# Graph attention: order of the first head's sums, early scores, and two query tiles kept on the chip

## What was changed

The score rows of heads 0 and 1 are fetched during the stage in front, into a place that lasts through both stages. Head 0 has seven mask groups instead of three, and is summed a source at a time into all 16 query tiles; the later heads are summed a source at a time into four query tiles. Query tiles 0 and 1 stay in SBUF for the nucleus steps, and the others are stored in four parts as they come.

```diff
 class Gat:
+        self.s1b = [room.take(f"s1b{u}", [P, N], F32) for u in range(2)]
...
 def lower_slope_sums(nc, k, gat, s1_rows, values):
         @block.sync
+            for h in range(2):
+                sp.dma_start(gat.s1b[h][:], s1_rows[h, :].partition_broadcast(P)).then_inc(s1_in, 16)
             sp.wait_ge(split, UNITS)
...
 def attention_heads(nc, k, gat, s1_rows, values):
-    OWN = 5
-    CUTS = (OWN, 11, NT)
+    OWN = ((0, 2, 5, 7), *((0, 5),) * (HEADS - 1))
+    REST = ((7, 9, 11, 13, NT), *((5, 11, NT),) * (HEADS - 1))
...
+            for g in range(VBUFS):
+                load_values(g)
+            for h in range(2, HEADS):
+                sp.wait_ge(by_vector, owned(h - 1))
+                sp.wait_ge(compared, rested(h - 1))
                 sp.dma_start(s1b[h % 2][:], s1_rows[h, :].partition_broadcast(P)).then_inc(s1_in[h % 2], 16)
...
         @block.vector
+            for n in range(len(OWN[0]) - 1):
+                compare_own(0, n)
+                mask_own(0, n)
+            for n in range(len(REST[0]) - 1):
+                mask_rest(0, n)
+            for h in range(1, HEADS):
+                if h >= 2:
+                    add_parts(h - 2, NQ - 1)
+                    dve.wait_ge(s1_in[h % 2], 16 * (h // 2))
+                compare_own(h, 0)
+                add_parts(h - 1, 0)
+                mask_own(h, 0)
+                add_parts(h - 1, 1)
+                mask_rest(h, 0)
+                add_parts(h - 1, 2)
+                mask_rest(h, 1)
...
         @block.tensor
+            def source(h, i, j):
+                q = i // QT
+                return nc.tensor.matmul(
+                    ps[q][:, i % QT // 2, (i % 2) * PARTS * BOTH:(i % 2 + 1) * PARTS * BOTH],
+                    B[h % 2][:, j, i * P:(i + 1) * P], V[h % VBUFS][:, j, :],
+                    start=j == 0 and i % 2 == 0, stop=j == NT - 1 and i % 2 == 1)
             for h in range(HEADS):
                 pe.wait_ge(V_in[h % VBUFS], 16 * (h // VBUFS + 1))
+                if h == 0:
+                    for j in range(NT):
+                        mask_there(h, j)
+                        for i in range(NT):
+                            last = source(h, i, j)
+                    last.then_inc(summed, NQ)
+                    continue
                 for q in range(NQ):
-                    if h:
-                        pe.wait_ge(added, (h - 1) * NQ + q + 1)
-                    for i in range(QT):
-                        for j in range(NT):
-                            if q == 0 and i == 0 and j in (0, *CUTS[:-1]):
-                                pe.wait_ge(masked, h * len(CUTS) + (0, *CUTS[:-1]).index(j) + 1)
-                            last = nc.tensor.matmul(...)
+                    pe.wait_ge(added, (h - 1) * NQ + q + 1)
+                    for j in range(NT):
+                        if q == 0:
+                            mask_there(h, j)
+                        for i in range(q * QT, (q + 1) * QT):
+                            last = source(h, i, j)
                     last.then_inc(summed, 1)
...
 def logit_factors(...):
+            def store_queries(a, b):
+                sp.wait_ge(q2_ready, b)
+                cols = slice(max(a, SLOTS) * P, b * P)
+                sp.dma_start(q_rows[:, cols], q2[:, cols].bitcast(F32)).then_inc(q2_out, 16)
             for t in range(NT):
+                if t > 1 and t % 4 == 1:
+                    store_queries(t - 4, t)
-            sp.wait_ge(q2_ready, NT)
-            sp.dma_start(q_rows, q2[:].bitcast(F32)).then_inc(q2_out, 16)
-            sp.wait_ge(q2_out, 16)
+            store_queries(NT - 3, NT)
+            sp.wait_ge(q2_out, 4 * 16)
...
         @block.vector
+                q = k.qT[t][:] if t < SLOTS else q2[:, at]
...
 def first_nucleus_step(...) and second_nucleus_step(...):
-    qT = [room.take(f"n0_qT{u}", [P, P], F32R) for u in range(SLOTS)]
+    qT = k.qT
-            for t in range(2 * SLOTS):
+            for t in range(SLOTS, 2 * SLOTS):
                 load_q(t)
             def logits(t):
-                pe.wait_ge(qT_in[t % SLOTS], 16 * (t // SLOTS + 1))
+                if t >= SLOTS:
+                    pe.wait_ge(qT_in[t % SLOTS], 16 * (t // SLOTS))
```

More of the change, by code:

```diff
@@ L393, in _, with lower_slope_sums @@
             ch.link(nc.vector.tensor_tensor(k.dinv[:], root[:], pos[:], ALU.mult))
-def lower_slope_sums(nc, k, gat, values):
+def lower_slope_sums(nc, k, gat, s1_rows, values):
     AT_ONCE = 4
@@ L413, in lower_slope_sums @@
     stored = nc.alloc_semaphore("lo_stored")
+    s1_in = nc.alloc_semaphore("lo_s1_in")
     with ExitStack() as ctx:
@@ L434, in _ @@
                 sp.dma_start(values[h], V[:, h, :, :, :]).then_inc(stored, 16)
+            sp.wait_ge(s1_in, 2 * 16)
             sp.wait_ge(stored, 16 * HEADS)
@@ L517, in attention_heads @@
     V = [room.take(f"hd_V{v}", [P, NT, PARTS * BOTH], BF16) for v in range(VBUFS)]
-    s1b = [room.take(f"hd_s1b{v}", [P, N], F32) for v in range(2)]
+    s1b = gat.s1b
     sums = room.take("hd_sums", [P, NT, BOTH], F32)
@@ L528, in attention_heads, with owned, rested @@
     pool_steps = nc.alloc_semaphore("hd_pool_steps")
+    def owned(h):
+        return sum(len(OWN[g]) - 1 for g in range(h))
+    def rested(h):
+        return sum(len(REST[g]) - 1 for g in range(h))
     with ExitStack() as ctx:
@@ L538, in load_values @@
                 sp.dma_start(V[h % VBUFS][:], values[h].rearrange("p j a n -> p j (a n)")).then_inc(V_in[h % VBUFS], 16)
[L540 to L543, removed]
+            for g in range(VBUFS):
[3 more added lines that the diff above has]
+                sp.wait_ge(compared, rested(h - 1))
                 sp.dma_start(s1b[h % 2][:], s1_rows[h, :].partition_broadcast(P)).then_inc(s1_in[h % 2], 16)
[L545 to L548, removed]
+                if h + VBUFS - 2 < HEADS:
                     load_values(h + VBUFS - 2)
@@ L566, in add_parts, with compare_own @@
                     AX.X, ALU.add).then_inc(added, 1)
[L568 to L572, removed]
+            def compare_own(h, n):
+                a, b = OWN[h][n:n + 2]
+                for j in range(a, b):
                     last = nc.vector.tensor_scalar(B[h % 2][:, j, :], s1b[h % 2][:], gat.minus_s2[:, j, h:h + 1], None,
@@ L575, in _, with mask_own, mask_rest @@
                 last.then_inc(by_vector, 1)
[L576 to L584, removed]
+            def mask_own(h, n):
+                dve.wait_ge(by_vector, owned(h) + n + 1)
+                mask(h, *OWN[h][n:n + 2]).then_inc(masked, 1)
+            def mask_rest(h, n):
+                dve.wait_ge(compared, rested(h) + n + 1)
+                mask(h, *REST[h][n:n + 2]).then_inc(masked, 1)
+            for n in range(len(OWN[0]) - 1):
[14 more added lines that the diff above has]
+                mask_rest(h, 1)
             add_parts(HEADS - 2, NQ - 1)
@@ L590, in _, with mask_there @@
         def _(pe):
+            def mask_there(h, j):
+                starts = (*OWN[h][:-1], *REST[h][:-1])
+                if j in starts:
+                    pe.wait_ge(masked, owned(h) + rested(h) + starts.index(j) + 1)
+            def source(h, i, j):
[4 more added lines that the diff above has]
+                    start=j == 0 and i % 2 == 0, stop=j == NT - 1 and i % 2 == 1)
             for h in range(HEADS):
                 pe.wait_ge(V_in[h % VBUFS], 16 * (h // VBUFS + 1))
-                for q in range(NQ):
-                    if h:
-                        pe.wait_ge(added, (h - 1) * NQ + q + 1)
-                    for i in range(QT):
-                        for j in range(NT):
-                            if q == 0 and i == 0 and j in (0, *CUTS[:-1]):
-                                pe.wait_ge(masked, h * len(CUTS) + (0, *CUTS[:-1]).index(j) + 1)
[L600 to L603, removed]
+                if h == 0:
[5 more added lines that the diff above has]
+                    continue
+                for q in range(NQ):
+                    pe.wait_ge(added, (h - 1) * NQ + q + 1)
[4 more added lines that the diff above has]
+                            last = source(h, i, j)
                     last.then_inc(summed, 1)
@@ L608, in _ @@
             for h in range(HEADS):
-                act.wait_ge(s1_in[h % 2], 16 * (h // 2 + 1))
                 if h >= 2:
+                    act.wait_ge(s1_in[h % 2], 16 * (h // 2))
                     act.wait_ge(summed, (h - 1) * NQ)
-                for a, b in zip(CUTS, CUTS[1:]):
+                for a, b in zip(REST[h], REST[h][1:]):
                     for j in range(a, b):
@@ L1181, in _ @@
                 dve.wait_ge(q2_summed, t + 1)
-                ch.link(copied_by_vector(nc, q2[:, at], psR[:, 0:P]))
-                nc.vector.tensor_tensor(q2[DA:P, at], psR[DA:P, 0:P], q2[DA:P, at].bitcast(F32),
-                                        ALU.subtract).then_inc(q2_ready, 1)
+                q = k.qT[t][:] if t < SLOTS else q2[:, at]
```

(14 more changed lines are left out.)

## What the kernel has to compute

```python
# layer 0: attention with 16 heads over the adjacency
scores = leaky_relu(score1[:, :, None] + score2[:, None, :], 0.2) + (1.0 - adj)[None] * MASK_VAL
attn   = softmax(scores, axis=-1)
hidden = einsum('hij,jhd->ihd', attn, seq)
...
# layer 2: two steps, each with a nucleus (top-p) softmax of the logits
for s in range(2):
    Q = Xa @ W1;  K = Xa @ W3
    logits = Q @ W2 @ K.T
    A  = softmax(logits kept up to a mass of 0.9)
    Xf = R @ Xf;  Xa = A @ Xa
    Z  = Z + (Xf @ U1s[s] + Xa @ U2s[s])
```

## Baseline

| | |
|---|---|
| median of 3 runs | 2680.32 us (2678.54 to 2683.79) |
| the profiled execution | 2683.34 us, its span 2681.6 us |
| TensorE busy | 2367.3 us (88%) |
| VectorE busy | 1689.3 us (63%) |
| ScalarE busy | 1238.6 us (46%) |
| mean granted TensorE clock | 0.944 |

### Its profile

The page is one execution under the profiler, slowest core; times in us unless marked ns, Lnnn a source line. Parts: engine busy times, 40 slices in busy tenths (PEclk is TensorE's granted clock), DMA queues, the critical chain, the costliest instruction groups (busy, mean ns, idle before and its releaser), DMA issues. The chain is left out here.

```text
span 2681.6 us, 31711 instructions
## 1 busy us (share of the span) xinstructions
PE 2367.3 (88%) x12496; PEld 1525.6 (57%) x12496; DVE 1689.3 (63%) x2373; ACT 1238.6 (46%) x1671; POOL 342.2 (13%) x249
## 2 busy tenths in 40 slices
PE   8789599999669997996999799899995999995899
PEld 4568599999437785553555355444442444442377
DVE  6830399998474333436556112699999999842845
ACT  5520689997132131222223111556888888410342
POOL 0000033333017200000000000153320000001100
PEclk9889799999889998997999899899997999997999
DMA  8040222220126113220000111111103000004512
GB/s 314 18 195 1 84 85 85 85 85 29 48 80 222 64 44 122 95 77 28 20 19 19 64 55 51 45 62 36 36 20 115 17 18 16 20 16 154 195 41 90
DMA packets 83263, 192.42 MB, mean 72 GB/s; under 512 B 11153, under 2 KB 15249, under 8 KB 78737
## 3 DMA queue, kind: packets, MB, share of 16 engines
q1 hardware_dynamic: 80800, 186.12, 19.6%
q10 hardware_dynamic: 2304, 4.20, 0.4%
HBM read 126.84 MB, written 63.44 MB: 71 GB/s over the span
## 5 line engine op out<-in xcount | busy, mean ns | idle before, releaser
L600 PE MATMUL hd_ps<-hd_V,hd_B 128*128 128x198 bf16 x4096 | 359.6, 249 | 33.4 <-DVE hd_B L556 33.4
L600 PEld LDWEIGHTS hd_ps<-hd_V,hd_B 128*128 128x128 fp8e4 x4096 | 356.2, 98 | 36.8 <-DVE hd_B L556 20.7
L614 ACT ACTIVATE hd_B<-hd_s1b,steep_s 128x2048 fp8e4<-128x2048 f32 x176 | 334.8, 1988 | 31.1 <-PE hd_ps L600 27.8
L1667 PE MATMUL n_banks<-X,AT 128*128 128x512 bf16 x1536 | 337.4, 379 | 0.0
L1688 PE MATMUL n_banks<-X,n_WT 128*128 128x512 f32 x512 | 253.9, 648 | 36.0 <-ACT n_WT L1785 36.0
L1667 PEld LDWEIGHTS n_banks<-X,AT 128*128 128x128 fp8e4 x1536 | 150.5, 98 | 182.4 <-issue 1.9
L573 DVE TENSOR_SCALAR hd_B<-hd_s1b,minus_s 128x2048 fp8e4<-128x2048 f32 x80 | 146.5, 1896 | 142.1 <-DMA hd_s1b<-s_rows 142.1
L1382 PE MATMUL n_banks<-X,n_WT 128*128 128x512 f32 x512 | 229.7, 596 | 7.0 <-ACT n_WT L1421 7.0
L488 PE MATMUL lo_ps<-lo_V,AT 128*128 128x264 bf16 x1536 | 182.7, 281 | 25.1 <-ACT C L480 12.9
L1688 PEld LDWEIGHTS n_banks<-X,n_WT 128*128 128x128 f32 x512 | 102.8, 209 | 154.6 <-issue 133.7
L784 PE MATMUL l_ps<-l_X,l_slots 128*128 128x512 f32 x768 | 177.6, 394 | 6.6 <-DVE l_X L777 6.6
(11 more groups left out here) (266 smaller groups left out, 3565.2 us busy)
## 6 DMA issues: line engine op xcount, KB each, us to landing
raw<-in_adjT SPq DMA_DIRECT2D x16, 1024.0 KB, 6.3
hd_s1b<-s_rows SPq DMA_DIRECT2D x16, 1024.0 KB, 6.5
ns_raw<-in_adj SPq DMA_DIRECT2D x64, 256.0 KB, 2.9
values<-lo_V SPq DMA_DIRECT2D x16, 792.0 KB, 11.5
hd_V<-values SPq DMA_DIRECT2D x16, 792.0 KB, 4.4
l_rows<-x SPq DMA_DIRECT2D x32, 256.0 KB, 2.7
hop_parts<-n_parts SPq DMA_DIRECT2D x16, 384.0 KB, 2.5
X<-hop_parts SPq DMA_DIRECT2D x1, 6144.0 KB, 19.7
```

What stands on the lines that cost most here:

```text
L600: last = nc.tensor.matmul(ps[q][:, i // 2, (i % 2) * PARTS * BOTH:(i % 2 + 1) * PARTS * BOTH], B[h % 2][:, j, (q * QT + i) * P:(q * QT + i ...
L614: last = nc.scalar.activation(B[h % 2][:, j, :], s1b[h % 2][:], ACT.Sigmoid, bias=gat.steep_s2[:, j, h:h + 1], scale=STEEP, saturate=False)
L1667: last = nc.tensor.matmul(out, k.AT[:, j, node * P:(node + 1) * P], k.X3[:, j, n, :], start=False, stop=m >= NT and j == NT - 1 and n == P ...
```

## Forecast, written ahead of the run

The prediction took TensorE to bound the attention stage. Gains of 17 us in attention and 6 us at the nucleus steps summed to 23 us, giving 2657 us, with a range of 2649 to 2668.

## Measured

Change in run time: -1.2%.

The changed kernel takes 2649.42 us (median of 4 runs, 2644.56 to 2651.47) against 2679.79 us before; the ratio is 0.9881, with a 95% interval of 0.9869 to 0.9894. That is 30 us faster, where 23 were forecast. The profiled execution took 2651.47 us, its span 2649.7 us.

What follows compares the result with a forecast made beforehand.

Steps and rivals of the forecast that it cites:

- Head 0 gains at its start, and head 1 ends 13 us earlier: Attention start: with scores early, head 0 ends near 324 instead of 344.90, head 1 near 355 instead of near 368.
- Later heads lose only some 4 us of waits: Attention behind the first heads: of 10.6 us of mask waits not counted as head 0's, some 4 should go.
- Matmuls that change their accumulator each time might be slower: Attention sums, slower case: 12 ns more on each of 4,096 matmuls adds 49 us, giving 2706; chance of slower 0.04.
- The query tiles give 6 us: Nucleus steps: the 2.3 us load leaves both chains, and the second step begins about 1.5 us earlier; together 6 us.
- 17 and 6: The forecast's two gains in us: 17 in the attention stage, 6 from query tiles at the nucleus steps.
- the first term: The attention stage's forecast gain of 17 us, from head 0's earlier start and fewer mask waits in later heads.

## Afterwards

### Why the prediction was right in its direction and too small

The main cause of the 30 us is in attention, 23.0 us of it (398.45 us to 375.42). TensorE's idle time in that stage fell from 38.9 to 19.6 us, because it waits less for masks in the first two heads and not at all behind them, and its busy time fell from 359.6 to 355.8 us, because its matmuls come a little closer together. Some 9 to 11 us came from the query tiles.

- *Head 0 gains at its start, and head 1 ends 13 us earlier.* Right: head 1 ended 12.8 us earlier in the span (367.05 to 354.26), 1.2 of it because the stage began earlier, so it ended 11.6 us earlier in the stage (73.71 to 62.12 us). Head 0 ended 23 us earlier in the stage, and half of it went back because head 1's masks weren't made. With head 0's old groups and order, and the scores still early, the stage was 8.8 us longer, so order and groups carry most of this part. The early scores by themselves brought 2.5 us at head 0's end. VectorE began at once, but ScalarE, which ends the chain of masks, first had its 1.28 us table load, hidden behind the score transfer before, and began 3.3 us earlier in the stage.
- *Later heads lose only some 4 us of waits.* This is the term that failed most: it measured 11.4 us. The forecast counted 10.6 of the 33.4 us of waits on masks for the later heads, and some 4 of these as gain. That reading missed a third wait of head 0:

```profile
312.87 1.17 PE L600 MATMUL hd_ps<-hd_V,hd_B 128*128 128x198 bf16 x6 [4.85 <-DVE hd_B L556]
```

So the later heads had 5.7 us of waits, in seven, and not some 4 but all of them went. Two things came on top that no wait records. Every second head took 0.94 us more than the one before it (23.16 against 22.22), where its wait is 0.78; that is 6.6 us in seven such heads, all gone. And the matmuls themselves, which the forecast left at their old pace, came faster: 22.22 us for 256 of them is 86.8 ns each, 21.89 us is 85.5, and 0.33 us in fourteen heads is 4.6 us. With the later heads tile by tile again, both came back and the stage was 14.1 us longer, 2.9 of it in head 1; with only their first four tiles source by source, the waits stayed away and the head took 22.14 us, as three quarters of the slower pace give.

- *Matmuls that change their accumulator each time might be slower.* The forecast named this as what could make the kernel slower; the sign was the other way. Source by source, where the accumulator changes each time, the matmuls came 85.5 ns apart, tile by tile 86.8. With tiles summed in pairs in two banks in turn, a head fell from 22.14 to 21.95 us. That does not show that only the accumulator just written costs: the mean spacing was 86.8, 85.9, 85.5 and 85.2 ns where the same accumulator comes back after one, two, four and sixteen matmuls, and just as often the matmuls take another source's values. It falls at every step, and which of the two is the cause stays open. The Trainium skill, "TensorE: Matmul & The Clock Gate", section "Wait — 56ns, not 53.3ns?", has back-to-back matmuls start N / 2.4 GHz plus about 2.5 ns apart at full clock. For 198 columns that is an estimate of 85.0 ns; the 85.5 measured source by source agrees, and the 86.8 tile by tile lies above it.
- *The query tiles give 6 us.* The removed transfers were priced nearly rightly, and what failed is that TensorE's clock behind them was put at nothing: this part measured 10.9 us, from the first key to the second step's first weighing matmul (763.0 to 752.1). TensorE's pause before the first logits fell from 5.80 to 3.44 us in the first step and from 6.42 to 2.25 in the second, 6.5 us together. Another 1.0 us lay between the first logits of the two steps, and 3.4 us in the opening of the second, where the first logits came every 0.23 us instead of 0.43. These stretches of the kernel before and of the kernel after, as TensorE's first sixteen matmuls of that step ran, show the granted clock (the third last number):

```profile
1688.00:1695.00 7.00, 6.47 (x16) 4.79 (x16) 2.53 (x3) 0.12 (x1) 0.00 (x0) 0.58 0.04 12
```

```profile
1660.00:1664.30 4.30, 3.91 (x16) 2.92 (x16) 2.00 (x5) 0.40 (x1) 0.00 (x0) 1.00 0.05 15
```

Before, most of them ran at 1.2 GHz after a pause of 6.42 us; after, all ran at 2.4 GHz, after one of 2.25 us. With the query part alone undone the same way took 10.2 us more, again more than the transfers. With the tiles kept and the pause lengthened to 4.85 us, the logits went back to 0.43 us, so the place of the tiles is not what makes them quick. That the pause alone decides is not shown: two kernels that keep the tiles and had a pause of 2.24 us began that step at the lower clock, and the same way took them 755.0 and 755.1 us. So some 3 of the 10.9 us do not come in every kernel that keeps the tiles, and here they were luck. The Trainium skill, "TensorE: Matmul & The Clock Gate", section "What's actually happening", has the clock follow how busy TensorE has been recently, and the point of change vary from run to run. These traces agree in so far as pauses of 2.24 and 2.25 us were followed by either clock.

The sum by stretches is 23.0 in attention and 10.9 for the query tiles, less 3.6 us in the neighbour sums that the change doesn't touch, and 1.6 of small rest: 31.9 us of span. So the forecast of 17 and 6 missed 6 us in the first term and 5 in the second.

### What to carry to other kernels

When a producer delivers a matrix in pieces, let the consumer use each piece for several outputs before it needs the next: the order decides how early the last piece is wanted, in every round and not only in the first. Read the loss from the lengths of whole rounds as well as from the table of waits, for a round also holds what no wait records. A removed wait can be worth more than its time when TensorE's clock is higher behind it; that part is seen only in the pace of the matmuls that follow, and it need not come in every kernel.

### What the runs showed of the hardware

Matmuls of 198 columns came 86.8 ns apart where each adds into the accumulator just written and takes another source's values, and 85.5 ns apart where each changes the accumulator and four in a row take the same source's values, both at a granted clock of 1.00. Two in a row from one source, in two accumulators in two banks in turn, gave 85.9 ns, and sixteen in a row, each into another accumulator, 85.2 ns. Whether the source or the accumulator sets these steps is not shown.

Before the second nucleus step, a pause of 2.12 to 2.25 us on TensorE was followed by full clock in three kernels (the kernel after, the one with head 0's old groups and order, and the one with tiles in pairs) and by half clock in two at 2.24 us (later heads tile by tile, and only four tiles source by source). Pauses of 6.07 and 6.42 us were followed by half clock from the first matmul on, and one of 4.85 us from the third.
